# Moving the additions of squares of a recurrent stage from VectorE to GpSimd

**Profiler page.** The page is one execution under the profiler, slowest core; times in us unless marked ns, Lnnn a source line. Parts: engine busy times, 40 slices in busy tenths (PEclk is TensorE's granted clock), DMA queues, the critical chain, the costliest instruction groups (busy, mean ns, idle before and its releaser), DMA issues. The chain is left out here.

```text
span 1770.2 us, 28896 instructions
## 1 busy us (share of the span) xinstructions
PE 1596.3 (90%) x10482; PEld 943.3 (53%) x10482; DVE 1278.4 (72%) x1791; ACT 1188.0 (67%) x2527; POOL 495.4 (28%) x421
## 2 busy tenths in 40 slices
PE   7999999999999985888887878999999999689986
PEld 3344444444443332666665544767766667456665
DVE  4877777777777769988865455666666666488885
ACT  5777877788777763888854346666666665467774
POOL 2111011111101115867731001222222222245552
PEclk9999999999999995999988569999999999889999
DMA  4000001000000004000000000000000000000001
GB/s 137 1 12 1 1 6 26 1 0 0 0 1 1 0 4 75 9 6 9 2 1 1 0 1 1 1 1 1 1 1 2 1 1 1 8 5 9 5 2 48
DMA packets 30817, 16.98 MB, mean 10 GB/s; under 512 B 8833, under 2 KB 29535, under 8 KB 30687
## 3 DMA queue, kind: packets, MB, share of 16 engines
q1 hardware_dynamic: 30414, 14.46, 3.1%
q10 hardware_dynamic: 272, 0.79, 0.1%
HBM read 13.14 MB, written 2.10 MB: 9 GB/s over the span
## 5 line engine op out<-in xcount | busy, mean ns | idle before, releaser
L589 POOL TENSOR_SCALAR gru_decay<-gru_zgate 128x512 f32<-128x512 f32 x96 | 75.2, 783 | 548.9 <-ACT gru_zgate L540 522.8
L2698 POOL TENSOR_TENSOR ffnh_region<-ffnh_region,self_rz 128x1024 f32<-128x1024 f32 x64 | 121.3, 1896 | 362.6 <-DVE self_rz L2729 362.6
L2673 ACT ACTIVATE ffnh_region<-self_scores,self_neg 128x128 f32<-128x128 f32 x512 | 179.2, 380 | 19.8 <-DVE self_neg L2724 19.8
L442 PE MATMUL gru_gate<-gru_xn,gru_whg 128*128 128x512 f32 x384 | 180.8, 593 | 3.1 <-DVE gru_xn L624 3.1
L1898 ACT ACTIVATE x_pt<-x_turned 77x512 f32<-77x512 f32 x256 | 137.9, 585 | 66.8 <-PE x_turned L1786 65.7
L446 PE MATMUL gru_hid<-gru_xn,gru_whg 128*128 128x512 f32 x384 | 180.4, 592 | 0.0
L454 PE MATMUL gru_out<-gru_y,gru_wo 128*128 128x512 f32 x384 | 178.2, 599 | 0.7 <-DVE gru_y L674 0.7
L1786 PE MATMUL x_turned<-const_ident,x_probs 128*77 128x128 f32 x1024 | 149.7, 293 | 22.0 <-POOL x_probs L1962 11.0
L1786 PEld LDWEIGHTS x_turned<-const_ident,x_probs 128*77 128x77 f32 x1024 | 122.5, 158 | 74.8 <-POOL x_probs L1962 25.9
L669 DVE SCALAR_TENSOR_TENSOR gru_ghid<-gru_hid,gru_half_c,gru_sighid 128x512 f32<-128x512 f32 x96 | 71.8, 748 | 106.9 <-ACT gru_sighid L541 106.8
L454 PEld LDWEIGHTS gru_out<-gru_y,gru_wo 128*128 128x128 f32 x384 | 70.2, 190 | 98.4 <-issue 76.1
(11 more groups left out here) (478 smaller groups left out, 3484.1 us busy)
## 6 DMA issues: line engine op xcount, KB each, us to landing
x0e_ctx_in<-in_ctx SPq DMA_DIRECT2D x16, 154.0 KB
gru_whg<-in_L_attn_Whg SPq DMA_DIRECT2D x3, 768.0 KB, 9.1
gru_xin<-in_x SPq DMA_DIRECT2D x8, 256.0 KB, 3.4
out<-x0e_vpad SPq DMA_DIRECT2D x8, 256.0 KB, 2.2
gru_wo<-in_L_attn_Wo SPq DMA_DIRECT2D x4, 384.0 KB, 7.9
gru_whg<-in_L_attn_Whg ACTq DMA_DIRECT2D x1, 768.0 KB
selfe_raw<-in_L_attn_Wq SPq DMA_DIRECT2D x1, 512.0 KB, 4.4
selfe_raw<-in_L_attn_Wk SPq DMA_DIRECT2D x1, 512.0 KB, 5.8
```

What stands on the lines that cost most here:

```text
L442: mm(ps_gate[n % 2][:, :], whg[:, l, k, DI + c * P:DI + (c + 1) * P], xn[u][:, k, :], start=(k == 0), stop=(k == KH - 1))
L2673: last = f(probs[n % 2][:, a, jj, :], ps_s[:, a, jj * T:(jj + 1) * T], ACT.Exp, bias=neg[n % 2][:, a, jj:jj + 1], accum_out=z[n % 2][:, a, ...
L2698: pool.tensor_tensor(probs[n % 2][:, :, :, :], probs[n % 2][:, :, :, :], whole, ALU.mult).then_inc(pn_ready.sem, 1)
```

**Old kernel.**

| what | value |
|---|---|
| time, median of 3 | 1771.86 us (1771.84 to 1774.59) |
| the profiled execution | 1771.93 us, span 1770.2 us |
| TensorE busy | 1596.3 us, 90% of the span |
| VectorE busy | 1278.4 us, 72% |
| ScalarE busy | 1188.0 us, 67% |
| GpSimd busy | 495.4 us, 28% |
| from 340 to 440 us: TensorE, VectorE, ScalarE, GpSimd busy | 97.13, 73.61, 79.35, 11.31 us of 100 |
| the granted TensorE clock from 340 to 440 us | 1.00 |

**Reference program.**

```python
def rmsnorm(x, gamma, dim):
    n = jnp.sqrt(jnp.sum(x * x, axis=-1, keepdims=True))
    return x / jnp.maximum(n, 1e-12) * dim ** 0.5 * (gamma + 1.0)

h = x @ Wp + bp                                  # 128 -> HID = 256
for i in range(L):                               # L = 4
    xn = rmsnorm(h, g1[i], HID)                  # "pre"
    hg = xn @ Whg[i] + bhg[i]
    hid, gate = (hg[..., :DI], hg[..., DI:])     # DI = 384
    ...                                          # y_t = (1 - z_t) * y_(t-1) + z_t * g(hid_t), z = sigmoid(gate)
    h = gru + h                                  # gru = y @ Wo[i] + bo[i]
    h = rmsnorm(h, g2[i], HID) + h               # "post"
h = rmsnorm(h, gf, HID)
return h @ Wf + bf
```

**Modification.** GpSimd takes the additions of "pre" and "post" from VectorE. Those of "post" keep their place in the list. Those of "pre" get a step of their own, pre_add, behind the last chunk's rec, where GpSimd makes that chunk's complement; VectorE had made them behind the scan of the second chunk. The addition at the end of a group (end_add1) stays on VectorE.

```diff
-                ORDER += [("rec", 0, u, l, 2), ("pre", nxt, other, above, 0), ("sigmoids", 0, u, l, 0)] + own[4]
+                ORDER += [("rec", 0, u, l, 2), ("pre_add", nxt, other, above, 0), ("pre", nxt, other, above, 0), ("sigmoids", 0, u, l, 0)] + own[4]
...
-        LEADING = (("load1", 0), ("load2", 0), ("load3", 0), ("pre_square", 0), ("pre_stat", 0), ("pre", 0))
+        LEADING = (("load1", 0), ("load2", 0), ("load3", 0), ("pre_square", 0), ("pre_add", 0), ("pre_stat", 0), ("pre", 0))
... (GpSimd)
-                    if kind == "rec":
+                    if kind in ("pre_add", "post_square"):
+                        q = 2 * l + (kind == "post_square")
+                        pool.wait_ge(sq_ready[u].sem, sq_ready[u].after(i, KH * (q + 1)))
+                        pool.nop(nofuse=True)
+                        pool.tensor_tensor(sq[u][:, 0, :], sq[u][:, 0, :], sq[u][:, 1, :], ALU.add).then_inc(sq_summed[u].sem, 1)
+                    elif kind == "rec":
... (VectorE)
-                    elif kind in ("pre_square", "post_square"):
-                        q = 2 * l + (kind == "post_square")
-                        dve.wait_ge(sq_ready[u].sem, sq_ready[u].after(i, KH * (q + 1)))
-                        add_squares(u, sq_summed)
```

**Predicted.** TensorE was taken to bound the recurrent stage, waiting for sums. Ordinary layers 9 to 13 us, six newly waiting layers 6 us, another six 2 us, "post" hidden: about +17 us, so 1789 us, range 1776 to 1806.

**After the run.** New time over old: 1.0144, so slower.

The kernel got slower: 1799.95 us as the median of four executions (1795.93 to 1802.78), against 1772.59 us for the kernel before on the same chip. The ratio is 1.0144, 95% interval 1.0122 to 1.0166, so about 27 us were lost.

The account below looks back on a forecast made before the run.

Parts of the forecast that it names:

- What bounds the stage: Recurrent stage: TensorE sets the pace, busy 97 of 100 us; VectorE's saved 0.7 to 1.0 us per addition is worth nothing.
- these sums would stay hidden: Additions of "post": six products stand between them and their statistic in TensorE's queue, so they should cost nothing.
- Main cause: Sum ahead of a layer: GpSimd adds only after the last complement, so the statistic's sum is ready later.
- The ordinary layers: About 18 layers already waiting 1.03 us: sum 0.5 to 0.7 us later, costing 9 to 13 us.
- The layers that had not waited: Layers where products of the loads or the stage's end delay TensorE: new waits, 6 us plus 2 us.
- six layers behind the end of a group: About six layers whose statistic starts without a wait: sum at about 344.9, new wait of 1 us each, 6 us.
- six with one more product: Another six layers, one more product ahead of the statistic: 0.1 to 0.7 us lost each, 2 us.
- The total: Whole kernel: about +17 us, 1789 us; slower by over 0.2% was given 0.84.
- The strongest way named to the other side: Complement falls to 0.62 us, ordinary sum about 0.6 us earlier, about 1765 us; faster by over 0.2% given 0.07.

**Why the kernel lost more than the sum said.**

**What bounds the stage: right.** The prediction held that TensorE sets the pace and that VectorE's saved time is worth nothing. VectorE's busy time fell from 1278.4 to 1251.8 us, and the kernel lost 27 us. With only the additions of the second norm of each layer ("post") on GpSimd, 32 additions off VectorE, the recurrent stage ended at 659.9 us against 659.5 before. That these sums would stay hidden held for all but the last, at the stage's end, which TensorE awaited 1.6 us in place of about 0.8.

**Main cause: right, and shown.** The sum of squares for the norm ahead of each layer ("pre") is late, because GpSimd makes it behind the last chunk's complement, 1 - z, which is its own work, and needs 1.26 us for it. TensorE's wait for the sums grew from 22.8 us in 20 waits to 46.0 us in 32, with 0.8 us more for one addition left on VectorE, so by 24.0 us; the recurrent stage grew by 23.6 us. (Two small terms about cancel out: 1.7 us lost once, while the granted clock stood at half for 3.5 us behind a wait of 2.12 us, and output products that ran 3.60 us in place of 3.68.) Two runs show it from both sides. With the additions put ahead of the complement, as long as ever, the stage ended at 659.9 us instead of 683.1. With them left in place and cut to 256 columns, which leaves half of the sum out (0.716 us at the fastest in place of 1.262, 31 times, 16.9 us), the wait fell by 17.0 us and the stage by 17.2.

**The ordinary layers: right, though by a term that was too small.** The prediction took 0.96 us for GpSimd's addition, in proportion to a longer product of 2307 ns, and let the sum come 0.5 to 0.7 us later than before. The addition took 1.26 us, and the wait grew from 1.03 to 1.72 us, by 0.69. Over 18 such layers that is 12.4 us, at the upper end of the 9 to 13 predicted. The proportion failed because the longer product is another operation: it multiplies, at 2307/1232 = 1.87 ns per column, while the addition took 1262/512 = 2.46 ns. Width alone does not explain it, since from 256 columns (0.716 us) to 512 each further column of the addition cost 546/256 = 2.13 ns. The Trainium skill, GPSIMD Engine Reference, section 4.1, calls a two-input elementwise operation about twice as slow on GpSimd as on VectorE; the trace comes near it, 1.26 us against 0.69 for the same addition, 1.8 times.

**The layers that had not waited: right in kind, low in part.** Predicted were 1 us in six layers behind the end of a group, and 0.1 to 0.7 us, 2 us together, in six with one more product. Read were 1.05 us in each of the first kind, but in seven layers, as the stage's first one (at 33.6 us) joins the six, and 0.6 us in each of the six of the second. That makes 7.4 and 3.5 us. With the 12.4 us of the ordinary layers and 0.7 us for the last sum of "post" it is the 24.0 us.

**The total: too small.** The terms of the prediction ran to 17 to 21 us and it took the low end, +17 us, where the recurrent stage lost 23.6 and the whole kernel 27. The step that failed is the size of the terms. Against +17 us the waits grew by 7 us more: 3.4 in the ordinary layers, where the low end rested on the price of 0.96 us for the addition, 1.5 in the layers with one more product, 1.4 in the seventh layer of the first kind and over, and 0.7 at the last sum of "post", for which nothing was allowed. Nothing was allowed for behind the stage either. Some 4 us of the median's 27.4 lie there, an estimate, as the stage was read from one execution of each kernel. This part changes from one execution to the next: the fastest executions, 1795.93 us of the changed kernel and 1771.84 us of the one before, differ by 24.1 us, about what the stage lost, and the kernel with the additions ahead of the complement ran between 1772.44 us at a mean granted clock of 0.940 and 1789.52 us at 0.929. In its profiled execution, whose recurrent stage took as long as before, 1777.3 - 659.9 = 1117.4 us were left behind the stage, as in the changed kernel (1118.0) and not as before (1110.7). In its second cross attention the mean granted clock was 0.91 over 234 us, where the kernel before had 0.94 over 228 us. So the late sum is not needed for this part; whether the additions on GpSimd have a share in it, and why the clock is granted differently there, stays open.

**What the prediction left out.** It reckoned with GpSimd being slower beside a busy VectorE, but not with the reverse. VectorE's value, the product that it makes ahead of each scan, took 1.51 us beside GpSimd's addition, 0.69 alone. In the changed kernel this is hidden, as TensorE waits longer for the sum: from 40 to 640 us no weight load waits for a scan, where before they waited 21.7 us. It shows where the sum is in time. With VectorE making all sums as before and GpSimd making additions that nobody waits for, the wait for the sums stayed at 21.2 us, the values took 11.2 us more in all, and the stage ended 11.8 us later. With the additions ahead of the complement the scan beside them took 2.18 us in place of 1.23, TensorE waited 12.4 us for the last scan, and the kernel ran at 1.0024 of before (0.9999 to 1.0049).

**The way to a faster kernel: misread.** The strongest way named to the other side had the complement fall to 0.62 us once VectorE's addition no longer ran beside it, and the sum come earlier. The complement stayed at 1.29 us (313.32 to 314.61 us), as it begins beside the second chunk's scan, which lasts to 314.19. And a sum in time is not enough: with the additions ahead of the complement the stage ended at 659.9 us, no earlier than before, because the longer scan used up what VectorE had saved.

**What to carry to other kernels.**

Moving work off a busy engine gains nothing where that engine is not waited for; price the move by the moment at which the result is ready in the new queue, behind what stands ahead of it there, and compare that with the moment at which the bounding engine asks. Take the price on the new engine from a row of the same operation and width where there is one, since scaling from a wider multiplication was 0.3 us short here, in some 30 layers. Then look for the next limit behind the wait, and for what the moved operation does to the engine that it left: putting the additions ahead of the complement removed the wait for the sums and gave it back as a wait for the last scan, as the scan beside each addition became longer by about what VectorE had saved.

**What the hardware showed unexpectedly.**

GpSimd and VectorE hold each other up a whole operation at a time. In the changed kernel GpSimd's addition runs from 314.58 to 315.84 us; VectorE's value, two inputs from SBUF, starts at 314.87 and ends at 316.38, which is the end of the addition plus 0.54 us, its own 0.69 less 0.15. With the additions ahead of the complement one runs from 302.61 to 304.06 us, and the scan that starts beside it at 302.97 ends at 305.15, which is 1.09 us behind the addition, its own 1.23 less 0.14. The complement takes 1.29 us when it starts beside a scan that lasts to 314.19, and 0.62 when it doesn't. VectorE's operation with one input from PSUM (gru_ghid) ran beside the other addition, the one from 355.81 to 357.07 us, in its usual 0.75 us. The Trainium skill, SBUF — State Buffer, section "SBUF: two separate sides", says that the two share a port pair as an exclusive lock, which VectorE's operations with two SBUF inputs need against a GpSimd operation that reads SBUF, and that the loser blocks for the whole of the other's instruction; the trace agrees with it in these places. The traces show the blocked time as length of the operation that lost, so none of their lists of waits names it.

The same code behind the recurrent stage took 1110.3 to 1118.0 us in the six profiled executions of this study, and the mean granted TensorE clock of the span fell in the same order: 0.942 (1110.3), 0.941 (1110.7), 0.940 (1112.2), 0.939 (1114.9), 0.937 (1117.4 and 1118.0). A difference of 5 us in the whole time of this kernel is therefore no proof of a change in the stage; the last instruction of the stage is the better mark.
